# Another order of the two images' blocks in a 25-step factorisation loop

### What is the reference?

```python
h = jnp.full((x.shape[0], cout, x.shape[2], x.shape[3]), 1.0 / cout, x.dtype)

def step(h, _):
    recon = conv2d(h, wt, HEADS)
    nu = x / jnp.maximum(recon, EPS)
    h = h * conv2d(nu, wp, HEADS)
    h = h / jnp.maximum(h.sum(axis=1, keepdims=True), EPS)
    return (h, None)
h, _ = lax.scan(step, h, None, length=ITERS)      # ITERS = 25
```

### What does the change do?

The blocks themselves stay as they are. Their order changes on three engines. `factor_sums` takes two flags, so that either part can open or close the accumulation, and for image 1 part two now comes first.

```diff
@@ ScalarE
             for i in range(1, ITERS):
-                seed(i, 0, 1)
                 seed(i, 0, 0)
                 inverse_sums(i - 1, 1)
+                seed(i, 0, 1)
+                seed(i, 1, 1)
                 seed(i, 1, 0)
                 inverse_sums(i, 0)
-                seed(i, 1, 1)
@@ VectorE
             for i in range(1, ITERS):
+                update(i - 1, 1, 1)
+                update(i - 1, 1, 0)
+                normalise(i - 1, 0, 1)
+                newton_product(i, 0, 0)
+                normalise(i - 1, 1, 1)
+                seed_ratio(i, 0, 0)
+                normalise(i - 1, 1, 0)
+                ratio(i, 0, 0)
+                seed_ratio(i, 0, 1)
                 newton_product(i, 0, 1)
-                seed_ratio(i, 0, 1)
-                newton_product(i, 0, 0)
-                update(i - 1, 1, 0)
-                update(i - 1, 1, 1)
                 ratio(i, 0, 1)
-                seed_ratio(i, 0, 0)
-                ratio(i, 0, 0)
-                normalise(i - 1, 1, 0)
-                normalise(i - 1, 1, 1)
+                newton_product(i, 1, 1)
+                seed_ratio(i, 1, 1)
                 update(i, 0, 0)
+                seed_ratio(i, 1, 0)
                 update(i, 0, 1)
+                ratio(i, 1, 1)
                 newton_product(i, 1, 0)
-                normalise(i, 0, 1)
-                seed_ratio(i, 1, 0)
+                ratio(i, 1, 0)
                 normalise(i, 0, 0)
-                ratio(i, 1, 0)
-                seed_ratio(i, 1, 1)
-                newton_product(i, 1, 1)
-                ratio(i, 1, 1)
...
@@ TensorE
-            def last_half_of_image_1():
+            def correlations_and_sums():
+                correlate(0, 0)
+                correlate(0, 1)
+                factor_sums(0, 0, True, False)
+                factor_sums(0, 1, False, True)
+                correlate(1, 1)
                 correlate(1, 0)
-                correlate(1, 1)
-                factor_sums(1, 0)
-                factor_sums(1, 1)
-
-            correlate(0, 1)
-            correlate(0, 0)
-            factor_sums(0, 0)
-            factor_sums(0, 1)
+
+            correlations_and_sums()
             with pe.Fori(0, ITERS - 1):
+                reconstruct(0, 0)
+                factor_sums(1, 1, True, False)
+                factor_sums(1, 0, False, True)
                 reconstruct(0, 1)
-                reconstruct(0, 0)
-                last_half_of_image_1()
-                correlate(0, 1)
-                correlate(0, 0)
+                reconstruct(1, 1)
                 reconstruct(1, 0)
-                factor_sums(0, 0)
-                factor_sums(0, 1)
-                reconstruct(1, 1)
-            last_half_of_image_1()
+                correlations_and_sums()
+            factor_sums(1, 1, True, False)
+            factor_sums(1, 0, False, True)
```

More of the change, by code:

```diff
@@ L814, in _ @@
             placed_input(0)
+            first_ratio(0, 0)
             first_ratio(0, 1)
-            first_ratio(0, 0)
             placed_input(1)
@@ L819, in _ @@
             update(0, 0, 1)
+            first_ratio(1, 1)
             first_ratio(1, 0)
-            normalise(0, 0, 1)
             normalise(0, 0, 0)
-            first_ratio(1, 1)
             for i in range(1, ITERS):
+                update(i - 1, 1, 1)
[7 more added lines that the diff above has]
+                seed_ratio(i, 0, 1)
                 newton_product(i, 0, 1)
-                seed_ratio(i, 0, 1)
-                newton_product(i, 0, 0)
-                update(i - 1, 1, 0)
-                update(i - 1, 1, 1)
                 ratio(i, 0, 1)
-                seed_ratio(i, 0, 0)
-                ratio(i, 0, 0)
-                normalise(i - 1, 1, 0)
-                normalise(i - 1, 1, 1)
+                newton_product(i, 1, 1)
+                seed_ratio(i, 1, 1)
                 update(i, 0, 0)
+                seed_ratio(i, 1, 0)
                 update(i, 0, 1)
+                ratio(i, 1, 1)
                 newton_product(i, 1, 0)
-                normalise(i, 0, 1)
-                seed_ratio(i, 1, 0)
+                ratio(i, 1, 0)
                 normalise(i, 0, 0)
-                ratio(i, 1, 0)
-                seed_ratio(i, 1, 1)
-                newton_product(i, 1, 1)
-                ratio(i, 1, 1)
+            update(ITERS - 1, 1, 1)
             update(ITERS - 1, 1, 0)
-            update(ITERS - 1, 1, 1)
+            normalise(ITERS - 1, 0, 1)
+            normalise(ITERS - 1, 1, 1)
             normalise(ITERS - 1, 1, 0)
-            normalise(ITERS - 1, 1, 1)
             for j in range(IMGS):
@@ L1041, in correlate, with factor_sums @@
                 mm.then_inc(S["cv_" + tag], 1)
-            def factor_sums(j, part):
+            def factor_sums(j, part, first, last):
                 tag = ("four", "two")[part] + str(j)
                 pe.wait_ge(S["hp_" + tag], 1)
-                for c in range(PARTS[part].start, PARTS[part].stop):
+                chunks = range(PARTS[part].start, PARTS[part].stop)
+                for c in chunks:
                     for half in range(2):
-                        mm = nc.tensor.matmul(sums[j][half_parts(half)], slot_ones, hf[:, j, c], start=(c == 0), stop=(c == PAIRS - 1))
-                        if half == 0 and c == PARTS[part].start:
+                        mm = nc.tensor.matmul(sums[j][half_parts(half)], slot_ones, hf[:, j, c], start=(first and c == chunks[0]),
+                                              stop=(last and c == chunks[-1]))
+                        if half == 0 and c == chunks[0]:
                             mm.then_inc(S["hp_" + tag], -1)
-                if part:
+                if last:
                     mm.then_inc(S[f"hsum{j}"], 1)
```

### What did one profiled run look like?

The page is one execution under the profiler, slowest core; times in us unless marked ns, Lnnn a source line. Parts: engine busy times, 40 slices in busy tenths (PEclk is TensorE's granted clock), DMA queues, the critical chain, the costliest instruction groups (busy, mean ns, idle before and its releaser), DMA issues.

```text
span 227.4 us, 13281 instructions; the slowest of 8 cores (223.3 to 227.4 us)
## 1 busy us (share of the span) xinstructions
PE 196.7 (87%) x5934; PEld 168.6 (74%) x5934; DVE 144.9 (64%) x606; ACT 104.5 (46%) x359; POOL 11.4 (5%) x23
## 2 busy tenths in 40 slices
PE   8899999999688988898888898889888889887875
PEld 5456579878677877787777787778777778877663
DVE  1787767338476677667777667666777766766421
ACT  2457491270345544544454554454445445444181
POOL 4250510000000000000000000000000000000000
PEclk9999999999999999999999999999999999999969
DMA  6920000000000000000000000000000000000001
GB/s 131 249 87 3 4 0 4 0 0 3 3 3 0 1 0 0 0 0 0 0 3 0 0 0 0 0 0 1 0 0 0 0 1 0 1 0 0 3 0 35
DMA packets 1487, 3.03 MB, mean 13 GB/s; under 512 B 288, under 2 KB 800, under 8 KB 1472
## 3 DMA queue, kind: packets, MB, share of 16 engines
q1 hardware_dynamic: 1472, 2.85, 4.7%
HBM read 2.65 MB, written 0.20 MB: 13 GB/s over the span
## 4 chain that ended last, share of the span: by engine, by line
PE 56%; ACT 22%; DVE 13%; issue 6%; DMA 2%; SPq 0%; DVEq 0%
PE image L1018 14%; PE image L1037 12%; ACT ry L480 10%; ACT ry L478 9%; PE sums L1049 7%; DVE rt L783 6%; PE sums L873 4%; DVE hf L809 3%; DVE hf L802 2%; PE image L1072 2%; DMA wqkv<-in_wqkv 2%; PE image L911 2%; PE image L1158 1%; PE image L1163 1%; ACT sums L486 1%
## 5 line engine op out<-in xcount | busy, mean ns | idle before, releaser
L1018 PE MATMUL image<-hf,band 64*64 64x64 f32 x2352 | 61.7, 222 | 9.5 <-DVE hf L809 9.5
L1018 PEld LDWEIGHTS image<-hf,band 64*64 64x64 f32 x2352 | 53.1, 134 | 13.7 <-issue 12.1
L1037 PE MATMUL image<-nf,band 64*64 64x64 f32 x2400 | 57.1, 220 | 1.0 <-DVE nf L795 1.0
L1037 PEld LDWEIGHTS image<-nf,band 64*64 64x64 f32 x2400 | 51.6, 134 | 3.0 <-issue 1.4
L783 DVE SCALAR_TENSOR_TENSOR rt<-image,ry 128x81 f32<-128x81 f32 (+1 forms) x96 | 27.3, 284 | 31.0 <-ACT ry L480 31.0
L478 ACT ACTIVATE ry<-image 128x81 f32<-128x81 f32 (+1 forms) x96 | 26.2, 273 | 43.8 <-PE image L1018 42.0
L1049 PE MATMUL sums<-hf,con 128*64 128x64 f32 x600 | 28.9, 229 | 12.9 <-DVE hf L802 12.5
L1049 PEld LDWEIGHTS sums<-hf,con 128*64 128x64 f32 x600 | 22.8, 137 | 17.5 <-issue 15.7
L480 ACT ACTIVATE ry<-ry 128x81 f32<-128x81 f32 (+1 forms) x96 | 29.4, 306 | 3.0
L809 DVE SCALAR_TENSOR_TENSOR hf<-sums,hf 128x64 f32<-128x64 f32 (+1 forms) x100 | 23.2, 254 | 11.6 <-ACT sums L486 11.1
L484 ACT ACTIVATE sums<-sums 128x64 f32<-128x64 f32 x50 | 10.4, 208 | 40.6 <-PE sums L1049 40.6
(11 more groups left out here) (181 smaller groups left out, 161.7 us busy)
## 6 DMA issues: line engine op xcount, KB each, us to landing
band<-in_band SPq DMA_DIRECT2D x1, 768.0 KB, 8.9
con<-in_con SPq DMA_DIRECT2D x1, 456.0 KB, 5.7
w<-in_w SPq DMA_DIRECT2D x1, 336.0 KB, 7.4
w<-in_w SPq DMA_DIRECT2D x1, 288.0 KB, 7.1
xw<-in_xw SPq DMA_DIRECT2D x1, 192.0 KB, 2.6
x<-in_x SPq DMA_DIRECT2D x1, 192.0 KB, 6.1
out<-out_t SPq DMA_DIRECT2D x2, 96.0 KB, 1.7
vec<-in_vec SPq DMA_DIRECT2D x1, 160.5 KB, 2.8
```

Of the source, the lines that this page charges most:

```text
L1018: mm = nc.tensor.matmul(outer(out, dy, dx), band[rows, 1, c, n], square(hf[rows, j, c]), start=(n == 0), stop=(n == len(NEAR) - 1), skip_g ...
L1037: mm = nc.tensor.matmul(square(out), band[rows, 0, q, n], outer(nf[rows, j, q], dy, dx), start=(n == 0), stop=(n == len(NEAR) - 1), skip_g ...
```

### What were the times without the change?

| what | value |
|---|---|
| median of 3 runs | 229.27 us (227.80 to 229.82) |
| profiled execution, its own time | 229.26 us |
| span of its slowest core (core 4) | 227.4 us; the eight cores: 223.3 to 227.4 |
| granted TensorE clock, cores | 0.992 to 1.000 of full speed |
| PE (TensorE matmul) busy | 196.7 us, 87% |
| DVE (VectorE) busy | 144.9 us, 64% |
| ACT (ScalarE) busy | 104.5 us, 46% |
| chain that ended last | PE 56%, ACT 22%, DVE 13%, issue 6% |

### What was predicted before the run?

It took the loop as bound by TensorE alternating with two small engines: 4.98 us of blocks plus 0.95 us exposed instead of 1.32, about 5.95 us a pass, 8.4 us off 229.3; forecast 221 us, between 215 and 227.

### Did it help?

New time over old: 0.9708, so faster.

The changed kernel takes 223.50 us (median of 4 runs, 221.62 to 227.06) against 229.55 us before (median of 4, 227.80 to 230.45). The ratio is 0.9708, with a 95% interval of 0.9659 to 0.9757: 2.9% or about 6.7 us faster (0.0292 x 229.55). The ratio leaves out the run of 227.06 us, in which one core took 224.2 us at a granted clock of 0.970.

A forecast was written before the change was run, and what follows sets the result against it.

The forecast's parts named there:

- what ends the 0.50 us wait: Before image 1's sums on TensorE: half of image 0's reconstruction (about 0.48 us), placed after image 1's correlation, removes the wait.
- The 0.37 us wait that should go: Before image 0's reconstruction: the wait goes because image 0's normalisation falls behind image 1's correlation.
- a new one of 0.45 to 0.55 us: Before image 1's reconstruction: inverse, normalisation and hand-over of 0.9 us, with only 0.48 us of work between.
- The sums directly behind their correlation, about 0.2 us: Image 0's sums: correlation's second half hides the larger part's update; the smaller part's leaves about 0.2 us exposed.
- Image 1's last ratio, about 0.2 us: Before image 1's correlation: its last ratio, late in VectorE's order, leaves about 0.2 us exposed.
- The sum: Per pass: 0.95 us exposed in place of 1.32, giving about 5.95 us; 24 times 0.35 is 8.4 us off.
- The way to a slower kernel: Smaller reconstruction parts take 0.68 us, not 0.48, and VectorE delays sums 0.2: pass 6.5 us, kernel 234; slower 0.06.

### Why was the prediction right on the time and wrong on the cause?

**The main cause.** The gain comes from one place in VectorE's order. Before, the update of the image whose sums come directly behind its correlation stood behind the other image's Newton product, which waits for a reciprocal from ScalarE. It does not need that product, but VectorE takes its blocks in the listed order: it stood idle for 0.23 us with the update ready, and then did the product first. So the sums began late and TensorE stood idle for 0.50 us in each of 24 passes. With the larger part of this update moved ahead of the product and of the seed ratio that needs the same reciprocal, and nothing else changed, the kernel before took 222.63 us against 228.78 (ratio 0.9721), and its pass fell from 6.30 to 6.01 us. With the product put ahead again in the changed kernel the 0.50 us wait came back and the kernel took 229.76 us (ratio 1.0046).

**The step that failed: what ends the 0.50 us wait.** The prediction said that half of image 0's reconstruction, set between image 1's correlation and its sums, would cover it. That compares blocks by the image's number. By role TensorE's order is the same before and after, with the two images exchanged: before, image 0 had exactly that part of a reconstruction ahead of its sums, and image 1 had its sums directly behind its correlation; now it is the other way round. With the exchange alone, and VectorE's order of before, the wait stayed at 0.50 us and the kernel took 230.04 us (ratio 1.0035). The wait went for another reason.

**The 0.37 us wait that should go.** The prediction had it go ahead of image 0's reconstruction and a new one of 0.45 to 0.55 us open ahead of image 1's. They are one wait under two names, 0.37 us before and 0.38 after. The range was also more than its own terms give: 0.9 us for inverse, normalisation and hand-over, less 0.48 us of work between, is 0.42.

The work at this place was mis-sized as well, because the split reconstruction is not two halves. Its larger part (32 of 48 matmuls) takes 0.62 us from start to start (125.61 to 126.23), its smaller part with the wait 1.06 (126.73 to 127.79): 1.68 us against 0.96 for a whole reconstruction. So the place costs 0.72 us in each pass, and before it cost the same (0.63 + 1.05).

The prediction's chain behind this wait was sums, inverse, normalisation. The chain of waits after begins elsewhere, at the reciprocal of the larger part (start us, us, what):

```profile
126.69 0.34 ACT ry L480
127.03 0.12 ACT sums L484
...
127.18 0.22 ACT sums L486
...
127.42 0.24 DVE hf L809
```

The sums were done at 126.80 (126.23 + 0.57), but the inverse stands behind that reciprocal in ScalarE's order and started at 126.94. By these numbers an estimated 0.1 us of the wait is again a ready block behind another one; no run moved it, so this is not shown.

**The sums directly behind their correlation, about 0.2 us.** Measured 0.30: the two steps take 1.83 us, where a correlation and sums issued back to back took 1.04 + 0.49 = 1.53 in the kernel before. The prediction had this exposure right and took it for new. It replaces the 0.50 us wait at the same step of the pass, where the two steps took 2.12 us, and so the gain at this step is 0.29 us, or 0.30 by the passes of 6.44 and 6.14 us, and not the 0.50 us of the wait.

**Image 1's last ratio, about 0.2 us.** The prediction let this ratio, late in VectorE's order, hold up image 1's correlation. There is no such cost. With VectorE's order kept and TensorE's loop turned elsewhere, the step from that correlation to the next block was 1.04 us, back to back. The 0.14 us that the step is longer in the changed kernel is the turn of TensorE's hardware loop. The prediction did not price it: before, the loop turned inside the 0.37 us wait and cost nothing, and the change moved the turn to a place where TensorE has no wait. Turned inside the wait again, the changed kernel took 219.93 us, a ratio of 0.9613 to the kernel before, where the change as it is has 0.9708.

**The sum.** The prediction took a pass to be its blocks back to back, 4.98 us, and what is exposed beside them: 1.32 us before, 0.95 after (0.55 + 0.2 + 0.2). Measured after is 1.16 us: 0.72 at the split reconstruction, 0.30 at the sums behind their correlation, 0.14 for the loop's turn. Before it was 0.72 and 0.59 (2.12 less 1.53), with 0.01 left to rounding. Predicted was thus a pass of 5.95 us, 0.35 less than before and 8.4 us in all; measured is 6.14 us, 0.16 less and 24 x 0.16 = 3.8 us in all. The update's place gives 24 x 0.30 = 7.2 us and the loop's turn takes back 24 x 0.14 = 3.4 us.

On the traced cores the stretch from the first correlation to the last matmuls on the factor is 4.8 us shorter (54.99 to 213.71 before, 53.49 to 207.40 after), so a further 1.0 us lies outside the steady passes. It appears with the exchange of the images: with that alone, and VectorE's order of before, about 2 us were saved there (24 passes longer by 0.14 us are 3.4 us, the stretch grew by 1.3). A likely place is the loop's entry, where TensorE waited 0.90 us for the first normalisation and now has image 1's first correlation to do; this was not worked out further.

The median span of the eight cores fell by 5.1 us (224.25 to 219.15). The measured 6.7 us, with an interval of about 1.1 us to either side, is more than that. In the profiled execution before, the slowest core lay 3.2 us above the median of the eight, after it 0.7 us; whether the change has a part in that spread was not tried. Set against 19 later runs of the kernel before (median 228.78 us), the changed kernel's 222.86 us (its median without the run of 227.06 us) is 5.9 us less.

**Luck in the number.** The time came out near the forecast 221 us although the steady passes gave less than half of the 8.4 us that were forecast for them. A further 1.0 us lies outside the passes, where the prediction priced nothing, and the rest of the 6.7 us is not accounted for. The gain that the passes do have comes from a block whose move the prediction did not price.

**The way to a slower kernel** that the prediction named, the smaller reconstruction parts taking 0.68 us each and the update late behind the other image's seed, describes the kernel before: there one smaller part stood alone and took 0.68 us (133.29), as it does after (126.73), and the update was late behind the other image's product. The change put the update right and left the smaller part as it was.

### What carries over to other kernels?

When the order of symmetric work is changed, write both orders by role and not by name; what is left after the exchange is the change, and here it was one block on VectorE. On an engine that works in order, look for a block that is ready but stands behind one that waits: the chain of waits shows it as a step from one tile to an unrelated one, here from the reciprocal through `rt` to `hf`. Price a wait by the time from start to start and not by its idle time: here 0.50 us of idle time was worth 0.30 us. If a loop on an engine that sets the end has a wait in it, turn the loop there.

### What did the runs show of the hardware?

The turn of TensorE's hardware loop cost 0.14 us in each pass (6.14 us against 6.00, same blocks in the same order) when it came between two blocks without a wait, and nothing that can be seen inside a wait of 0.38 us. The Trainium skill, Advanced Engine Details and Errata, section Control Flow Timing, gives about 108 ns for a compare-and-branch. The measured turn is about 0.03 us longer than that figure; the trace does not show what the turn is made of.

The same work in a pass (two reconstructions, two correlations, two sums) took 6.00 us with the update early and the loop's turn inside the wait, 6.14 with the update early and the turn between blocks, 6.30 with the update late and the turn inside the wait, and 6.44 with the update late and the turn between blocks. Here the two costs, 0.30 and 0.14 us, add.
